# Gate rows on four column groups of the array, and the clip of alpha moved to VectorE

**Profiler page.** How to read it: one execution, slowest core, us unless ns; L and a number is a source line. 1 busy time by engine, 2 the same in 40 slices (tenths; PEclk the granted TensorE clock), 3 DMA queues, 4 the chain that set the end, 5 groups by cost and what they waited for, 6 DMA issues and landing times.

```text
span 265.5 us, 2466 instructions
## 1 busy us (share of the span) xinstructions
PE 224.9 (85%) x756; PEld 119.9 (45%) x756; DVE 234.0 (88%) x476; ACT 153.0 (58%) x162; POOL 50.9 (19%) x49
## 2 busy tenths in 40 slices
PE   0267985999999999899999989999999659915975
PEld 0123442544444454244444434458888624203663
DVE  4899998679999999898969499999969978998995
ACT  1140135365575996479631999999000449977940
POOL 1000030000250110771140000000120200007992
PEclk9999996799999999999999999999999779985898
DMA  6999100000300010100100101100000000000233
GB/s 222 332 370 373 39 0 2 0 0 0 80 0 0 1 42 0 40 0 0 40 1 0 40 2 40 40 0 0 2 1 0 0 1 2 0 0 1 79 118 121
DMA packets 7069, 13.22 MB, mean 50 GB/s; under 512 B 944, under 2 KB 2960, under 8 KB 7056
## 3 DMA queue, kind: packets, MB, share of 16 engines
q1 hardware_dynamic: 6640, 12.85, 15.1%
q10 hardware_dynamic: 416, 0.21, 0.3%
HBM read 8.86 MB, written 2.10 MB: 41 GB/s over the span
## 4 chain that ended last, share of the span: by engine, by line
DVE 47%; PE 34%; issue 7%; ACT 6%; DMA 3%; POOL 1%; SPq 0%; DVEq 0%; ACTq 0%; POOLq 0%
PE ps L487 12%; PE ps L477 12%; DVE arena L1091 7%; PE ps L505 7%; DVE small L1285 6%; DVE small L1050 3%; DMA img<-in_x 3%; DVE wave L1308 2%; DVE img L1300 2%; DVE arena L989 2%; ACT xnT L721 1%; POOL small L354 1%; PE ps L464 1%; DVE arena L1130 1%; DVE lh L989 1%
## 5 line engine op out<-in xcount | busy, mean ns | idle before, releaser
L477 PE MATMUL ps<-xnT,winT 128*128 128x512 f32 x128 | 60.2, 620 | 4.5 <-ACT xnT L721 3.3
L487 PE MATMUL ps<-arena,fold 128*128 128x512 f32 x128 | 56.6, 594 | 0.9 <-ACT arena L757 0.9
L1091 DVE SCALAR_TENSOR_TENSOR arena<-ps,par,arena 128x510 f32<-128x510 f32 (+2 forms) x48 | 35.3, 745 | 9.0 <-ACT arena L730 7.9
L477 PEld LDWEIGHTS ps<-xnT,winT 128*128 128x128 f32 x128 | 24.9, 199 | 36.1 <-issue 31.6
L487 PEld LDWEIGHTS ps<-arena,fold 128*128 128x128 f32 x128 | 24.1, 190 | 30.9 <-issue 28.9
L354 POOL TENSOR_TENSOR small<-small 128x4 f32<-128x4 f32 x8 | 8.9, 1108 | 109.7 <-DVE small L1058 109.7
L505 PE MATMUL ps<-woutT,wave 128*128 128x256 f32 x128 | 28.0, 379 | 0.0
L505 PEld LDWEIGHTS ps<-woutT,wave 128*128 128x128 f32 x128 | 24.3, 190 | 4.2 <-issue 1.0
L365 POOL TENSOR_TENSOR arena<-arena,gates 128x512 f32<-128x512 f32 x10 | 13.1, 1336 | 54.6 <-DMA gates<-gate_row 33.6
L730 ACT ACTIVATE arena<-ps,par 128x512 f32<-128x512 f32 x16 | 12.3, 777 | 16.4 <-PE ps L477 16.4
L1130 DVE TENSOR_TENSOR_SCAN arena<-arena 128x256 f32<-128x256 f32 x32 | 19.9, 676 | 2.0 <-ACT arena L779 1.7
(11 more groups left out here) (138 smaller groups left out, 336.1 us busy)
## 6 DMA issues: line engine op xcount, KB each, us to landing
img<-in_x SPq DMA_DIRECT2D x4, 512.0 KB, 9.7
w_raw<-in_w_t SPq DMA_DIRECT2D x2, 1024.0 KB, 14.3
gates<-gate_row SPq DMA_DIRECT2D x16, 128.0 KB, 2.3
out<-img SPq DMA_DIRECT2D x7, 256.0 KB, 2.1
arena<-in_w_x SPq DMA_DIRECT2D x1, 1024.0 KB, 10.5
arena<-in_w_dt_t SPq DMA_DIRECT2D x1, 1024.0 KB, 12.5
winT<-in_w_in_t SPq DMA_DIRECT2D x1, 1024.0 KB, 14.9
arena<-in_wd SPq DMA_DIRECT2D x1, 576.0 KB, 8.4
```

The lines of the kernel that those rows point to most:

```text
L477: last = nc.tensor.matmul(bank(X0 + m % 2 if part == 0 else DZ[m]), lhsT=winT[:, c:c + P], rhs=xnT[:, k * NTOK + g * GRP:k * NTOK + (g + 1 ...
L487: last = nc.tensor.matmul(out, lhsT=w[:, k * stride + at:k * stride + at + P], rhs=xcv[g % 2][:, k * GRP:(k + 1) * GRP], start=k == 0, sto ...
L1091: ins = V.scalar_tensor_tensor(dst[:, :, j:], src[:, :, 0:SIDE - j], w, dst[:, :, j:], MUL, ADD)
```

**Old kernel.**

| what | value |
|---|---|
| median of 3 executions | 267.02 us (266.03 to 267.39) |
| the profiled execution: its own time, its span | 267.66 us, 265.5 us |
| TensorE matmul busy | 224.9 us (85%) |
| VectorE busy | 234.0 us (88%) |
| ScalarE busy | 153.0 us (58%) |
| GpSimd busy | 50.9 us (19%) |
| mean granted TensorE clock | 0.952 |
| chain that ended last, by engine | VectorE 47%, TensorE 34%, issue 7%, ScalarE 6%, DMA 3% |

**Reference program.**

```python
x_conv = silu(conv(x_proj))
x_ssm  = einsum('blh->blo', x_conv, W_x)            # B: 16 columns, C: 16 columns, dt_in: the rest
dt     = softplus(dt_in @ W_dt.T + b_dt)
alpha  = sigmoid(dt * 0.1)
B_gate = sigmoid(mean(B, axis=-1))                  # one number for each token
gated  = (1.0 - alpha) * B_gate * x_conv
alpha_c = clip(alpha, 0.01, 0.99)
h[t]   = alpha_c[t] * h[t-1] + gated[t]             # along the tokens
C_gate = sigmoid(mean(C, axis=-1))
y      = (h * C_gate + D * x_conv) * silu(z)
out    = y @ W_out.T
```

**Modification.** The gate rows were one product of four accumulated 128-column matmuls. Now four matmuls with 32 weight columns each write to four separate groups of 32 partitions of one bank; ScalarE copies the bank to `gate_row`, and one further matmul with a 0/1 matrix `pick` sums the four parts and spreads them over the 128 partitions. The tanh and sigmoid step is as before. Gate rows of a group are issued earlier or later than before, and the sum separately. `pick` is made by two VectorE instructions at the start.

The decay was three ScalarE passes (tanh, relu, affine, the last two being the clip). Now it is two (tanh, affine) in place, and VectorE clips with one more instruction for each call of `recur`. The product before the scans now reads alpha in place of the tanh. The two tiles that held `tdt` and `alpha` become a double buffer `dtb`, and the waits on `b_formed` and `state_out` go.

```diff
-                product(g, bank(GB), gw, P, 0).then_inc(gate_summed, 1)
+                for k in range(MT):
+                    if k % 2 == 0:
+                        pe.wait_ge(xcv_ready, 2 * g + k // 2 + 1)
+                    last = nc.tensor.matmul(bank(GB)[k * 32:(k + 1) * 32, :], lhsT=gw[:, k * P + 48:k * P + 80],
+                                            rhs=xcv[g % 2][:, k * GRP:(k + 1) * GRP], start=True, stop=True)
+                last.then_inc(gate_parts, 1)
+
+            def gate_sums(g):
+                pe.wait_ge(parts_ready, g + 1)
+                nc.tensor.matmul(bank(GB), lhsT=pick[:, :], rhs=gate_row[:, :], start=True, stop=True)\
+                    .then_inc(gate_summed, 1)
...
             def last_group(g):
 
-                gate_rows(g)
                 for m in range(MT):
                     time_step(g, m)
+                    if m == 1:
+                        gate_sums(g)
...
             def soft_plus(g, m):
 
                 act.wait_ge(u_ready, MT * g + m + 1)
-                if g >= 1:
-                    act.wait_ge(b_formed, MT * (g - 1) + m + 1)
-                t = tdt[:, m * GRP:(m + 1) * GRP]
+                t = dtb[g % 2][:, m * GRP:(m + 1) * GRP]
...
+            def take_parts(g):
+                act.wait_ge(gate_parts, g + 1)
+                if g >= 1:
+                    act.wait_ge(b_spread, 32 * g)
+                    act.wait_ge(c_spread, 32 * g)
+                A(gate_row[:, :], bank(GB), ACT.Copy).then_inc(parts_ready, 1)
...
             def decay(g, m, n):
 
                 act.wait_ge(dt_done, MT * g + m + n)
-                if g >= 1:
-                    act.wait_ge(state_out, MT * (g - 1) + m + n)
-                c = slice(m * GRP, (m + n) * GRP)
-                A(tdt[:, c], tdt[:, c], ACT.Tanh, scale=0.05).then_inc(t_ready, n)
-                act.wait_ge(t_ready, MT * g + m + n)
-                link(A(alpha[:, c], tdt[:, c], ACT.Relu, scale=-1.0, bias=c98))
-                A(alpha[:, c], alpha[:, c], ACT.Identity, scale=-0.5, bias=c99).then_inc(alpha_ready, n)
+                t = dtb[g % 2][:, m * GRP:(m + n) * GRP]
+                link(A(t, t, ACT.Tanh, scale=0.05))
+                A(t, t, ACT.Identity, scale=0.5, bias=gate_half).then_inc(alpha_ready, n)
...
+                    if g == 2:
+                        silu_z(g, 0)
                     decay(g, 2, 2)
+                    if g == 1:
+                        take_parts(g + 1)
...
-                if g:
+                if g in (1, 3):
                     silu_z(g, 0)
                 silu_z(g, 1)
+                if g == 2:
+                    take_parts(g + 1)
...
             def recur(g, m0, k):
...
-                dve.wait_ge(t_ready, MT * g + m0 + k)
-                V.scalar_tensor_tensor(st[:, c], tdt[:, c], 1.0, st[:, c], SUB, MUL).then_inc(b_formed, k)
-                dve.wait_ge(b_formed, MT * g + m0 + k)
                 dve.wait_ge(alpha_ready, MT * g + m0 + k)
+                link(V.scalar_tensor_tensor(st[:, c], alpha[:, c], 1.0, st[:, c], SUB, MUL))
+                link(V.tensor_scalar(alpha[:, c], alpha[:, c], 0.01, 0.99, MAX, MIN))
```

More of the change, by code:

```diff
@@ L84, in build @@
         one_row = sb("one_row", P)
-        small = sb("small", 248)
+        pick = sb("pick", P)
+        small = sb("small", 250)
         ps = ctx.enter_context(nc.psum_tensor("ps", [P, 8 * BANK], fp32))
@@ L134, in build @@
         gate_half = cut(1)
-        c98 = cut(1)
-        c99 = cut(1)
+        kind_rows = cut(2)
         def tile(n, cols=2048):
@@ L143, in build @@
         silz = [tile(3), silz_odd[:, :]]
-        tdt, alpha = tile(4), tile(5)
+        dtb = [tile(4), tile(5)]
         rec = [tile(6), tile(7)]
-        wx_raw = tdt
-        wdt_raw = alpha
+        wx_raw = dtb[0]
+        wdt_raw = dtb[1]
         hid = arena[:, 0:HT * NTOK]
@@ L220, in build @@
         silz_ready = sem("silz_ready")
+        gate_parts = sem("gate_parts")
+        parts_ready = sem("parts_ready")
+        pick_ready = sem("pick_ready")
         gate_summed = sem("gate_summed")
@@ L230, in build @@
         state_out = sem("state_out")
-        t_ready = sem("t_ready")
-        b_formed = sem("b_formed")
         alpha_ready = sem("alpha_ready")
@@ L517, in group @@
                     turn_maxima(0, 2, OB)
-                gate_rows(g)
+                    gate_sums(g)
                 if g == 0:
+                    gate_rows(g)
+                    pe.wait_ge(pick_ready, 1)
                     project(0, g + 1, 2)
+                    gate_sums(g)
                     project(0, g + 1, 3)
@@ L534, in group @@
                 time_step(g, 2)
+                if g == 0:
+                    gate_rows(g + 1)
                 if g == GPS - 1:
@@ L546, in group @@
                     project(1, g, 2)
+                    gate_sums(g + 1)
                     project(1, g, 3)
@@ L758, in silu_z @@
                     .then_inc(silz_ready, 1)
-            def gate_sigmoid(g):
-                act.wait_ge(gate_summed, g + 1)
+            def take_parts(g):
+                act.wait_ge(gate_parts, g + 1)
                 if g >= 1:
@@ L765, in gate_sigmoid @@
                     act.wait_ge(c_spread, 32 * g)
+                A(gate_row[:, :], bank(GB), ACT.Copy).then_inc(parts_ready, 1)
+            def gate_sigmoid(g):
+                act.wait_ge(gate_summed, g + 1)
                 v = gate_row[:, :]
                 link(A(v, bank(GB), ACT.Tanh, scale=0.5))
-                A(v, v, ACT.Identity, scale=gate_half, bias=gate_half).then_inc(gate_ready, 1)
+                A(v, v, ACT.Identity, scale=0.5, bias=gate_half).then_inc(gate_ready, 1)
             def decay(g, m, n):
                 act.wait_ge(dt_done, MT * g + m + n)
-                if g >= 1:
-                    act.wait_ge(state_out, MT * (g - 1) + m + n)
-                c = slice(m * GRP, (m + n) * GRP)
-                A(tdt[:, c], tdt[:, c], ACT.Tanh, scale=0.05).then_inc(t_ready, n)
-                act.wait_ge(t_ready, MT * g + m + n)
-                link(A(alpha[:, c], tdt[:, c], ACT.Relu, scale=-1.0, bias=c98))
-                A(alpha[:, c], alpha[:, c], ACT.Identity, scale=-0.5, bias=c99).then_inc(alpha_ready, n)
+                t = dtb[g % 2][:, m * GRP:(m + n) * GRP]
+                link(A(t, t, ACT.Tanh, scale=0.05))
+                A(t, t, ACT.Identity, scale=0.5, bias=gate_half).then_inc(alpha_ready, n)
             def group(g):
@@ L787, in group @@
                     last_tap(g + 1, 1)
+                if g == 0:
+                    take_parts(g)
+                    last_tap(g + 1, 2)
                 gate_sigmoid(g)
                 if g == 0:
-                    last_tap(g + 1, 2)
                     last_tap(g + 1, 3)
@@ L926, in constants @@
                 step(V.memset(mhalf, -0.5))
[L927 to L930, removed]
+                step(V.memset(gate_half, 0.5))
                 step(V.memset(magic, MAGIC))
@@ L934, in constants @@
                 dve.wait_ge(consts_ready, 1)
+                dve.wait_ge(ident_ready, 1)
+                link(V.tensor_reduce(kind_rows, ident[:, :].rearrange("p (k h n) -> p h n k", k=4, h=2)[:, :, 0],
+                                     AX.X, ADD))
+                V.tensor_scalar(pick[:, :].rearrange("p (h n) -> p h n", h=2),
+                                kind_rows.unsqueeze(2).broadcast_to([P, 2, 64]), 1.0, None, MUL)\
+                    .then_inc(pick_ready, 1)
                 dve.wait_ge(ident_ready, 1)
@@ L1116, in recur @@
             def recur(g, m0, k):
-                xc, st = xcv[g % 2], rec[g % 2]
+                xc, alpha, st = xcv[g % 2], dtb[g % 2], rec[g % 2]
                 c = slice(m0 * GRP, (m0 + k) * GRP)
```

**Outcome.** Change in run time: +1.9%.

| what | before | changed |
|---|---|---|
| median | 266.61 us (265.59 to 267.39, 6 runs) | 271.57 us (269.62 to 273.35, 6 runs) |
| ratio | | 1.0186, 95% interval 1.0135 to 1.0236 |
| the profiled execution: its own time, its span | 267.66, 265.5 us | 271.38, 269.3 us |

The change costs 5.0 us. The forecast time of 270.2 us is 3.6 above the median of 266.61; the forecast itself was +3.2 on the first three executions' 267.02. Ratios leave out executions more than 1.5% above the fastest of the same kernel, medians don't, so the two can differ a little.

The account below looks back on a forecast made before the run. VectorE bounds the kernel to 112 us, TensorE to 145, and VectorE again from the scans at 151.08 to 187.63. Sum: 1.8 - 1.7 + 0.9 + 2.75 - 0.5 = +3.2, so 270.2 us, between 267.2 and 272.8.

Parts of the forecast that it names:

- Group 0's clips: Group 0's recurrence, ahead of the convolutions releasing TensorE at 112.36 us: clips add about 1.75 us, so TensorE's stretch starts 1.8 later.
- The column groups overlap: Gate product of group 2 on TensorE: parts and sum take about 1.7 us instead of 3.4, saving 1.7.
- serial column groups: Alternative at the gate rows: if the column groups don't overlap, the kernel takes 2.6 us more.
- TensorE reaches 145 us at about +0.1: End of TensorE's stretch from 112 us: starting 1.8 us later and saving 1.7 at the gate rows leaves about +0.1.
- From the end of group 2's softplus to the mixed rows: VectorE up to 187.63 us: scans start 0.8 to 0.9 us later, remaining clips add 2.75, a wait of 0.5 goes.
- TensorE's gain at the last group: Last group's start: TensorE gains over 3 us, then loses it waiting for y and the banks that VectorE empties.
- The strongest way to a faster kernel: VectorE's waits shrink beyond the clip's cost, last two groups come 4 to 5 us earlier: about 265 us; faster chance 0.17.

**Why the prediction was right, and what it left out.**

The change made the kernel 5.0 us slower (266.61 to 271.57 us, ratio 1.0186, interval 1.0135 to 1.0236). The prediction said 270.2 us, with a range of 267.2 to 272.8, from a sum of +3.2 on 267.02 (3.6 above 266.61). The way and the main cause were right; one step of the sum failed.

**The main cause is the clip on VectorE**, as forecast. With that one instruction left out of each call of `recur` and all else changed, the kernel took 267.14 us, ratio 1.0018 (0.9986 to 1.0049). With the decay and the clip changed and the gate rows as they were it took 273.73 us, ratio 1.0267. The chain of waits runs through VectorE where the clips were put. In their profiles the kernel without the clip is 1.7 us shorter around group 0's clips, 3.0 from group 2's recurrence to the mixed rows and 1.5 at the lower clock between them that is told below; it gives 1.7 back in the last stretch, where its own clock fell.

**Group 0's clips: 1.75 us forecast, 1.66 measured.** They stand ahead of the convolutions that release TensorE, with no wait of VectorE to fall into; the stretch took 14.82 us for 13.16. The Trainium skill, "VectorE: DVE Perf Modes", section "Mode 2×_2P — use both read ports for one tensor", says that a float32 `tensor_scalar` in SBUF can handle two elements at a time and a two-tensor operation can't. The trace agrees: 694 ns for a clip of 1024 columns, 1222 for the product of two tensors of that size.

**The column groups overlap, as forecast.** The gate product of group 2 took 3.60 us before, and the step behind it began 3.44 us after it; the steps behind the four parts and behind their sum now begin 1.00 and 0.86 us after them. So 1.6 us are saved there, where 1.7 were forecast. The Trainium skill, "TensorEngine Tiling (Array Packing)", section "Key Properties", says that different tiles work in parallel; the eight records of 605 ns within 1.06 us agree. What serial column groups would have cost no run here shows.

**The step that failed: "TensorE reaches 145 us at about +0.1".** TensorE held the end from 112 to 145 us, and by the forecast it would come to the end of that stretch only 0.1 us late: 1.8 of loss by group 0's clips against 1.7 of gain by the gate rows, with TensorE at full clock all along. Counted from the start of group 0's recurrence, TensorE reached that point 1.5 us later than before (2.2 in a second profile of the same kernel). For the loss and the gain meet in one wait. The shorter gate rows, which stand earlier now, bring TensorE there earlier and the clips bring VectorE there later, so TensorE's wait for the convolutions grew from 0.97 to 4.66 us. With the decay and clip changed alone it was 2.32, with all but the clip changed 3.04, so each side did a part. Behind it the granted clock over four microseconds was 0.57 (0.50 in a second profile), mostly 1.2 GHz, and the next pair of convolutions came 1.5 us late (6.66 us for 5.20; 6.99 in the second profile). With matmuls of no use in that gap the clock stayed at 1.00, the stretch took 5.20 again, and TensorE reached the point in question only 0.3 us late, near the +0.1 of the forecast. The Trainium skill, "TensorE: Matmul & The Clock Gate", section "What's actually happening", gives two states of that clock, half and full, set by how busy TensorE has lately been; the trace agrees, with 0.50 behind the wait in the second profile and 1.00 where the wait was filled. With this and a later gap filled, the stretch from group 0's recurrence to the second set's rows was 3.2 us longer than before, just the forecast's sum, which had left the clock out; in two profiles without filling it was 4.2 and 4.9 longer. The medians (270.83 us with both filled, 271.57 and 272.13 without) point the same way, but the intervals of their ratios overlap, so a share of about 1 us for the clock is likely and not proven.

**From the end of group 2's softplus to the mixed rows: 3.15 us forecast (0.9 + 2.75 - 0.5), 2.8 measured** (softplus ends 0.67 us later in the profile, the first mixed row 3.49). The scans there came later because the product now waits for alpha itself; VectorE's idle time ahead of the product grew from 2.21 to 2.96 us.

**TensorE's gain at the last group was lost, as forecast.** It began the last time steps at 154.4 us, not 157.2, and then waited 1.83 us for y and 0.91 for a bank. The strongest way to a faster kernel, waits of VectorE shrinking by more than the clips add, did not come about: from its product for group 2 to the mixed rows VectorE had 1.7 us of waits to give before, and those went, against 3.3 us of clips.

**What the forecast did not say** is that the gate rows gave nothing by themselves. With the decay as before and only the gate rows changed the kernel took 266.39 us, ratio 1.0008 (0.9979 to 1.0036). In its profile TensorE waited 2.17 us at the transposes, and a time step behind that wait took 5.30 us instead of 3.60 at a granted clock of 0.58; the clock fell once more behind a later wait. Against 2.2 us won in between, the stretches behind these two falls were 1.9 and 1.6 us longer. That execution was 1.7 us slower than the median of its kernel, so why the median shows no gain stays open. Beside the clip the gate rows did help: without them the kernel took 273.73 us, with them 271.57 and 272.13.

**What to carry to other kernels.**

An instruction moved off a half-idle engine costs its full length where the receiving engine's timeline has no waits: look at that stretch, not at the totals (here ScalarE was idle for 42% of the span before the change, and VectorE ran without a gap around group 0's recurrence). When one change makes an engine faster and the engine it waits for slower, the two effects meet in one wait, and for TensorE a wait of some microseconds can cost clock behind it as well. Try the two halves of a combined change by themselves, and don't add them up: here one half alone was worth nothing, the other alone cost 7 us, and the two together cost 5.0.

**What the runs showed of the hardware.**

- The lower clock is not a matter of the wait's length alone. In the stretches compared here the clock fell behind TensorE waits of 4.67, 4.66, 2.58, 2.32, 2.17, 2.12, 2.05 and 1.83 us, and stayed at 1.00 behind waits of 3.04, 2.58, 1.81, 1.80 and 0.97 us. Two executions of the very same kernel, at the same place, differ: behind 1.83 us it fell to 0.57 and sixteen records took 5.77 us, behind 1.81 it stayed and they took 4.08. The fall behind 1.83 us cost nothing later: the stretch of VectorE that follows took 13.75 us in the one and 13.76 in the other.
- Useless matmuls can keep it up: ten records in the gap, and the granted clock behind it was 1.00 in both profiles that had them, against 0.57 and 0.50 in the two of the changed kernel that did not.
- Four float32 matmuls with 32 weight columns each on four column groups, 128 rows and 512 columns, took 1.06 us together, where four of 128 columns took 3.60.
- Executions of the changed kernel took 269.6 to 273.4 us (12 of them), and the three slowest have the lowest mean clock (0.936, against 0.947 for the two fastest). The kernel before scattered less beside them (265.4 to 267.4 us in 23), but as much beside the later runs (265.0 to 269.0 in 17), so the scatter is not the change's alone.
